# Sparse graph attention on one core: another order of the tiles, and gathers that wait slot by slot for room

## The chip, the core and the metric

The kernel runs on one core of a Trainium2 chip. The core has five engines that run side by side, each through its own queue of instructions in order: TensorE (PE), VectorE (DVE), ScalarE (ACT), GpSimd (POOL) and SyncE (SP). They wait for each other by semaphores. DMA transfers are issued by SP, ACT and POOL and run on sixteen DMA engines that all queues share. The metric is the device time of one launch in microseconds.

## The reference

```python
adj = jnp.maximum(adjacency_matrix, jnp.eye(n))          # 4096 x 4096, 0/1, about two ones per row
keys = jnp.einsum('nj,hjk->hnk', node_matrix, Wks)       # 8 heads of 64, node_matrix 4096 x 256
queries = jnp.einsum('nj,hjk->hnk', node_matrix, Wqs)
values = jnp.einsum('nj,hjk->hnk', node_matrix, Wvs)
atts = jnp.einsum('hqk,hmk->hqm', queries, keys) / key_dim ** 0.5
atts = jax.nn.softmax(atts - 1e+16 * (1.0 - adj)[None, :, :], axis=-1)
y = jnp.einsum('hqm,hmk,hko->qo', atts, values, Wo)
out = _layernorm(x + y, axis=-1)
```

Since a node has few neighbours, the kernel never builds the 4096 x 4096 attention. It finds each node's neighbours, gathers their rows of keys and values and works on those alone.

## The kernel before

**First phase.** The 32 adjacency tiles (128 rows of 4096 numbers, 2 MB each) are loaded by SP in four pieces each. TensorE packs a tile into one PSUM bank (`pack`, L599 and L602); VectorE picks the largest keys out of it (`largest`, L1003) and, every four tiles, decodes them into lists of neighbours. Beside this, TensorE projects x into keys and values (L623), and ScalarE stores them as a table in DRAM, `kv_table`, one row of 1024 numbers per node. The nodes of the first 16 adjacency tiles are sorted by their number of neighbours; so are those of the second 16 later. Sorted, 128 nodes at a time make a tile of the second phase.

**Second phase.** 32 such tiles are worked through, 16 from each half. Tile number `i` of a half has a fixed number of slots, `CAPS[i]` = 12, 5, 5, 4, 4, 4, 3, 3, 3, 3, 2, 2, 2, 2, 2, 1: one for each neighbour its nodes can have. `ORDER` says in which order the tiles are taken; below, "tile t" is the one at place t of `ORDER`. Per tile:

- GpSimd: `fetch(t)` issues one indirect DMA per slot, `arena<-kv_table,near` (L547), 128 rows of 4 KB; then `fetch_x`, the gather of the tile's own x rows two places ahead (L535), and `give(t - 7)`, which scatters finished rows to the output (L554) and waits for `normed`.
- TensorE: `turned` (L667) transposes the x rows, `query` (L679) projects them, `accumulate` (L698, four transposing matmuls per slot, counted by the semaphore `pv_ps`) adds the weighted values up, `project_sum` (L711, L714) makes the output rows. Step v runs `query(v + 2)`, `turned(v + 3)`, `pack` of a late adjacency tile, `accumulate(v - 1)`, `project_sum(v - 1)`.
- VectorE: `score` (L1172 multiplies, L1175 sums, up to six slots at once), `soften` (six small steps, L1189 to L1211), `weigh` (L1224, up to four slots at once). Step v runs `score(v)`, `soften(v)`, `weigh(v - 1)`, then `scan` of a late adjacency tile.
- ScalarE: the exponentials (`weights`, L870), its share of the weighing (L880, eight instructions a slot; `SHARE` is 4 slots of a 12-slot tile, 2 of five, 1 of four, three or two, none from place 28 on), the copy of the sums (L888) and the norm (L899 to L905), in the order weights(v), weigh(v - 1), turned(v + 3), copies(v - 1), norm(v - 2).

**Where the phases overlap.** The last eight adjacency tiles, 24 to 31, are packed and scanned one per step in steps 0 to 7 of the second phase. They use two buffers in turn, so adjacency tile 26 can be loaded when 24 is packed, and so on; `itself` (L974) on VectorE waits for each to land. TensorE's step 0 turns x(3) ahead of packing adjacency tile 24. At step 9 (`SORT_AT`) VectorE sorts the second half (`send_to_places`) and only then scores tile 9.

**Room for the gathers.** The gathered rows lie in an arena of 25 slots, and 8 more from place 12 on (those of the adjacency buffers). `rooms()` gives each tile a run of neighbouring slots, those that were used longest ago, and the number of the accumulate that must be over before they may be overwritten: the latest over all its slots. `fetch` waits once for that number, ahead of the tile's first gather.

```python
            a = min(range(n - c + 1), key=lambda a: (max(user[a:a + c]), a))
            plan.append((a, max(user[a:a + c]) + 1))
```

Of the kernel before, what the change touches and what calls it, by code (L numbers as in the profile page):

```python
# [6 lines left out]
def graph_attention_resnorm_kernel(nc, x, adj, wks, wqs, wvs, wo, out):  # L7
# [32 lines left out]
    GT = 16  # L40
# [3 lines left out]
    LIMITS = [(0, 1, 12), (1, 3, 5), (3, 6, 4), (6, 10, 3), (10, 15, 2), (15, 16, 1)]  # L44


    ORDER = [15, 12, 7, 13, 3, 10, 2, 9, 11, 0, 14, 5, 4, 8, 1, 6] + [GT + i for i in (2, 11, 12, 8, 4, 3, 10, 13, 1, 0, 5, 6, 14, 9, 7, 15)]
    CAP = [CAPS[i % GT] for i in ORDER]
    EARLY = GT
    BETWEEN = 8  # L50
# [15 lines left out]
    def rooms():  # L66

        user = [-1] * (SLOTS + MORE)
        plan = []
        for t, c in enumerate(CAP):  # L70
            n = SLOTS + MORE if t >= MORE_FROM else SLOTS
            a = min(range(n - c + 1), key=lambda a: (max(user[a:a + c]), a))
            plan.append((a, max(user[a:a + c]) + 1))
            user[a:a + c] = [t] * c
        return plan

    ROOM = rooms()

    def scanned_from(slot):
# [34 lines left out]
    with ctx:  # L114
# [3 lines left out]
        def sem(name):  # L118
            return ctx.enter_context(nc.semaphore(name))
# [138 lines left out]
        pv_ps = sem("pv_ps")  # L258
# [124 lines left out]
        def gathered(t):  # L383

            return arena[:, ROOM[t][0]:ROOM[t][0] + CAP[t], :]
# [28 lines left out]
        def unpacked(engine, t):  # L414

            engine.wait_ge(adj_used, sum(e <= t for e in BY_PE))
            if any(e <= t for e in BY_DVE):
                engine.wait_ge(adj_used_dve, sum(e <= t for e in BY_DVE))
# [57 lines left out]
        def _(pool):  # L476
# [50 lines left out]
            def fetch_x(t):  # L527

                place = ORDER[t]
                pool.wait_ge(near_ok, t // GT + 1)  # L530
# [7 lines left out]
            def fetch(t):  # L538

                place = ORDER[t]  # L540
                if SCANNED[t]:
                    unpacked(pool, SCANNED[t] - 1)
                if ROOM[t][1]:
                    pool.wait_ge(pv_ps, ROOM[t][1])
                for a in range(CAP[t]):

                    nc.gpsimd.indirect_dma_start(gathered(t)[:, a, :], None, kv[:, :],  # L547
                                                 bass.IndirectOffsetOnAxis(ap=near[:, place, 1 + a:2 + a], axis=0),
                                                 bounds_check=N - 1, oob_is_err=False).then_inc(kv_in[t % RING], 16)

            def give(t):

                pool.wait_ge(normed, t + 1)
                nc.gpsimd.indirect_dma_start(out[:, :], bass.IndirectOffsetOnAxis(ap=near[:, ORDER[t], 0:1], axis=0),  # L554
                                             joined_sb[:, t % RESULTS, :], None).then_inc(given[t % RESULTS], 16)
# [12 lines left out]
            for t in range(T + LAG):  # L568
                if t < T:
                    fetch(t)  # L570
                while asked <= ahead(t):
                    fetch_x(asked)
                    asked += 1
                if t >= LAG:
                    give(t - LAG)
# [382 lines left out]
        def _(dve):  # L958
# [219 lines left out]
            def soften(t):  # L1178
# [3 lines left out]
                if now:  # L1182
# [6 lines left out]
                    nc.vector.scalar_tensor_tensor(out=l, in0=l, scalar=SCALE,  # L1189
                                                   in1=mask[:, ORDER[t], 0:c].unsqueeze(2).to_broadcast([P, c, H]),  # L1190
                                                   op0=ALU.mult, op1=ALU.add).then_inc(masked, 1)
# [133 lines left out]
```

## Time and profile before

| | |
|---|---|
| Time, median of 3 runs | 498.43 us (496.92 to 499.63) |
| Time of the profiled execution | 498.1 us |
| Its span, first to last instruction | 496.3 us |
| TensorE matmuls busy | 412.0 us (83%) |
| VectorE busy | 320.5 us (65%) |
| GpSimd busy | 222.7 us (45%) |
| ScalarE busy | 198.7 us (40%) |
| 114 gathers of keys and values on GpSimd (L547) | 124.1 us busy, 74.5 us idle ahead of them |
| Bytes moved by DMA | 150.20 MB, 303 GB/s over the span |

The first phase fills the DMA engines; the second runs from about 193 us, when GpSimd issues the first gather, to the end. A timeline row gives start and length of an instruction (or of a run of like ones, with their count), and in brackets how long its engine stood idle before it and what ended that. A row with `128x3072` is six slots of a 12-slot tile, `128x2560` a 5-slot tile, `128x2048` four slots, and so on, which is how a row is put to its tile.

### The profile page before, as it was taken

To read this page: it belongs to the slowest core of one execution; us is meant where nothing else is said; L and a number is where in the kernel's file an instruction comes from. 1 tells how busy PE (TensorE), PEld (TensorE's weight loads), DVE (VectorE), ACT (ScalarE), POOL (GpSimd) and SP (SyncE) were. 2 spreads that over 40 slices of the span, in tenths; PEclk is the share of its full clock that TensorE was granted. 3 is DMA by queue.
4 is the path that set the end of the run, shared out by engine and by line. 5 is a ranking of instruction groups with operands and counts; after the bars stand their busy time and mean duration, and the time that the engine had idled before them with its cause. 6 is when DMAs were issued, how large, how long until landed. Compare 5 with 4: busy or idle time off the path is not lost.

```text
span 496.3 us, 5840 instructions
## 1 busy us (share of the span) xinstructions
PE 412.0 (83%) x1634; PEld 241.7 (49%) x1634; DVE 320.5 (65%) x812; ACT 198.7 (40%) x647; POOL 222.7 (45%) x230
## 2 busy tenths in 40 slices
PE   5799899868999996867969963799999993579990
PEld 2233333323444441334536652477777772457880
DVE  1016151240599952834899969999999964999920
ACT  2222222121234430122434710397778763168650
POOL 4000000000057213776304777277787777788420
PEclk9999999996999997796998988599999997769996
DMA  9999999989999999999998467387778786566400
GB/s 276 385 413 407 411 411 411 393 290 412 411 398 387 408 391 414 404 404 407 405 377 317 164 197 242 117 260 256 239 250 284 249 274 229 187 210 197 161 32 24
DMA packets 54545, 150.20 MB, mean 303 GB/s; under 512 B 14654, under 2 KB 19518, under 8 KB 54512
## 3 DMA queue, kind: packets, MB, share of 16 engines
q1 hardware_dynamic: 25376, 69.35, 36.4%
q0 software_dynamic: 20064, 59.62, 34.9%
q10 hardware_dynamic: 9072, 20.84, 10.8%
q8 instruction: 15, 0.25, 0.2%
q14 instruction: 18, 0.15, 0.1%
HBM read 137.50 MB, written 21.11 MB: 320 GB/s over the span
## 4 chain that ended last, share of the span: by engine, by line
PE 35%; SPq 16%; DMA 16%; DVE 11%; POOL 9%; issue 8%; ACT 3%; POOLq 0%; DVEq 0%
DMA arena<-in_adj_dram 12%; SPq L439 12%; PE bank L623 10%; PE bank L698 6%; PE bank L714 6%; POOL arena L547 6%; PE bank L599 4%; PE bank L679 4%; DVE row L1172 3%; PE bank L711 3%; SPq L448 3%; DVE lg L1175 2%; ACT arena L880 2%; DMA row_x<-in_x_dram,near 2%; POOL out_dram L554 2%
## 5 line engine op out<-in xcount | busy, mean ns | idle before, releaser
L547 POOL DMA_INDIRECT arena<-kv_table,near x114 | 124.1, 1088 | 74.5 <-issue 44.0
L623 PE MATMUL bank<-w,xT 128*128 128x512 f32 x256 | 117.9, 605 | 1.7 <-DMA w<-in_L_gnn_Wks_dram 1.7
L1003 DVE MAX8 keys<-bank 128x8 int32<-128x128 f32 x112 | 24.9, 285 | 102.3 <-PE bank L602 102.3
L599 PE MATMUL bank<-arena,digit 128*128 128x512 bf16 x224 | 60.9, 417 | 29.0 <-POOL arena L511 15.3
L880 ACT ACTIVATE arena<-arena,pr 128x64 f32<-128x64 f32 x296 | 73.3, 335 | 0.0
L1172 DVE TENSOR_TENSOR row<-arena,bank 128x1024 f32<-128x1024 f32 (+4 forms) x32 | 64.4, 2013 | 13.4 <-DMA arena<-kv_table,near 12.2
L623 PEld LDWEIGHTS bank<-w,xT 128*128 128x128 f32 x256 | 47.4, 195 | 50.2 <-issue 49.6
L838 ACT COPY row<-bank 128x512 f32<-128x512 f32 x64 | 37.5, 586 | 72.9 <-PE bank L623 71.8
L698 PE MATMUL bank<-ident,arena 128*128 128x128 f32 x456 | 61.6, 290 | 6.1 <-DVE arena L1224 5.7
L1175 DVE TENSOR_REDUCE lg<-row 128x16 f32<-128x1024 f32 (+4 forms) x32 | 64.6, 2020 | 1.1
L714 PE MATMUL bank<-wo_sb,oT_sb 128*128 128x256 f32 x256 | 62.7, 388 | 0.0
L698 PEld LDWEIGHTS bank<-ident,arena 128*128 128x128 f32 x456 | 55.0, 150 | 10.4 <-issue 8.6
L511 POOL TENSOR_SCALAR_AFFINE_SELECT arena<-arena 128x128 f32<-128x128 f32 x16 | 4.8, 303 | 113.1 <-DMA arena<-in_adj_dram 113.1
L599 PEld LDWEIGHTS bank<-arena,digit 128*128 128x128 bf16 x224 | 21.2, 101 | 68.0 <-POOL arena L511 23.2
L714 PEld LDWEIGHTS bank<-wo_sb,oT_sb 128*128 128x128 f32 x256 | 46.3, 190 | 11.3 <-ACT oT_sb L888 6.1
L679 PE MATMUL bank<-w,row 128*128 128x512 f32 x80 | 40.6, 632 | 12.4 <-DVE row L1172 11.9
L554 POOL DMA_INDIRECT out_dram<-joined_sb,near x32 | 36.3, 1133 | 29.7 <-ACT joined_sb L905 22.7
L1224 DVE TENSOR_TENSOR arena<-arena,pr 128x1536 f32<-128x1536 f32 (+3 forms) x32 | 44.9, 1409 | 1.0
L888 ACT COPY oT_sb<-bank 128x512 f32<-128x512 f32 x32 | 18.8, 586 | 59.3 <-PE bank L698 59.3
L535 POOL DMA_INDIRECT row_x<-in_x_dram,near x32 | 32.4, 1013 | 18.2 <-issue 9.2
L829 ACT COPY xT<-bank 128x256 f32<-128x256 f32 x32 | 11.9, 372 | 59.3 <-PE bank L610 53.0
L516 POOL DMA_INDIRECT order_table<-rec,rank x16 | 18.6, 1162 | 20.6 <-DVE rank L1084 16.0
(103 smaller groups left out, 402.3 us busy)
## 6 DMA issues: line engine op xcount, KB each, us to landing
arena<-in_adj_dram SPq DMA_DIRECT2D x128, 512.0 KB, 18.4
kv_table<-row ACTq DMA_DIRECT2D x32, 512.0 KB, 8.2
row_x<-in_x_dram ACTq DMA_DIRECT2D x31, 128.0 KB, 6.6
arena<-kv_table,near POOLq DMA_INDIRECT x114, 5.3
w<-in_L_gnn_Wks_dram SPq DMA_DIRECT2D x2, 256.0 KB, 4.2
w<-in_L_gnn_Wvs_dram SPq DMA_DIRECT2D x2, 256.0 KB, 5.1
w<-in_L_gnn_Wqs_dram SPq DMA_DIRECT2D x2, 256.0 KB, 17.3
wo_sb<-in_L_gnn_Wo_dram SPq DMA_DIRECT2D x1, 512.0 KB, 7.2
```

The lines of the kernel that those rows point to most:

```text
L439: sp.dma_start(adj_buffer(t)[:, m], adj_t[t, :, m]).then_inc(adj_in[BUFFER[t]], 16)
L547: nc.gpsimd.indirect_dma_start(gathered(t)[:, a, :], None, kv[:, :], bass.IndirectOffsetOnAxis(ap=near[:, place, 1 + a:2 + a], axis=0), bo ...
L554: nc.gpsimd.indirect_dma_start(out[:, :], bass.IndirectOffsetOnAxis(ap=near[:, ORDER[t], 0:1], axis=0), joined_sb[:, t % RESULTS, :], None ...
L599: last = nc.tensor.matmul(packed_ps, digit[:, k, :], halves[:, k * BANK:(k + 1) * BANK, 1], start=(k == 0), stop=False)
L623: last = nc.tensor.matmul(banks[KV + 2 * (n % 2) + j][:], xT[:, n % 2, c, :], w[:, c, j * HK:(j + 1) * HK], start=(c == 0), stop=(c == DC ...
L679: last = nc.tensor.matmul(banks[Q_PS + n % 2][:], x_turned(t)[:, c, :], w[:, c, 2 * HK:], start=(c == 0), stop=(c == DC - 1))
L698: last = nc.tensor.matmul(banks[OT_PS[t % 2]][:, k * P:(k + 1) * P], v[:, a, HK + k * P:HK + (k + 1) * P], ident[:], start=(a == 0 and k = ...
L714: last = nc.tensor.matmul(y_ps_of(t), oT_sb[:, k, :], wo_sb[:, k, :], start=False, stop=(k == HC - 1))
L880: last = nc.scalar.activation(part, part, ACT.Copy, scale=pr[:, t % SIDES, a, h:h + 1])
L1172: nc.vector.tensor_tensor(prod[:, 0:b - a, :], k[:, a:b, :], q.unsqueeze(1).to_broadcast([P, b - a, HK]), ALU.mult).then_inc(products, 1)
L1175: nc.vector.tensor_reduce(lg[:, s, a:b, :], prod[:, 0:b - a, :].rearrange("p c (h k) -> p c h k", h=H), AX.X, ALU.add).then_inc(scores, 1)
L1224: nc.vector.tensor_tensor(val4[:, a:b], val4[:, a:b], p, ALU.mult).then_inc(weighted, 1)
```

## The change

Two things are edited. `ORDER` has another order of the sixteen tiles in each half. And `rooms()` keeps, for each tile, the number of the accumulate for each slot by itself (of runs whose latest use is equally old it now prefers the one with the smaller sum); `fetch` waits ahead of a slot's gather, for the largest number met so far, when that is more than what it waited for already.

```diff
-    ORDER = [15, 12, 7, 13, 3, 10, 2, 9, 11, 0, 14, 5, 4, 8, 1, 6] + [GT + i for i in (2, 11, 12, 8, 4, 3, 10, 13, 1, 0, 5, 6, 14, 9, 7, 15)]
+    ORDER = [15, 2, 13, 3, 12, 7, 5, 9, 6, 11, 0, 14, 4, 8, 1, 10] + [GT + i for i in (2, 12, 4, 8, 11, 0, 13, 1, 3, 5, 6, 7, 14, 10, 9, 15)]
...
-            a = min(range(n - c + 1), key=lambda a: (max(user[a:a + c]), a))
-            plan.append((a, max(user[a:a + c]) + 1))
+            a = min(range(n - c + 1), key=lambda a: (max(user[a:a + c]), sum(user[a:a + c]), a))
+            plan.append((a, [e + 1 for e in user[a:a + c]]))
...
-                if ROOM[t][1]:
-                    pool.wait_ge(pv_ps, ROOM[t][1])
                 for a in range(CAP[t]):
+                    left = max(ROOM[t][1][:a + 1])
+                    if left and (a == 0 or left > max(ROOM[t][1][:a])):
+                        pool.wait_ge(pv_ps, left)
```

By `CAPS`, the slots of the tiles at places 0 to 31 are

- before: 1, 2, 3, 2, 4, 2, 5, 3, 2, **12**, 2, 4, 4, 3, 5, 3, then 5, 2, 2, 3, 4, 4, 2, 2, 5, **12**, 4, 3, 2, 3, 3, 1
- now: 1, 5, 2, 4, 2, 3, 4, 3, 3, 2, **12**, 2, 4, 3, 5, 2, then 5, 2, 4, 3, 2, **12**, 2, 5, 4, 4, 3, 3, 2, 2, 3, 1

The first 12-slot tile goes from place 9 to 10, the second from 25 to 21. Each half has 57 slots in both. By `rooms()` the accumulates that the first 12-slot tile waits for were, for its twelve slots, 1, 2, 2, 3, 3, 3, 4, 4, 5, 5, 5, 5 in count (so `pv_ps` at 5 ahead of all); now they are 2, 3, 3, 4, 4, 4, 4, 5, 5, 6, 6, 6, each ahead of its own slot.

On GpSimd, at the start of the second phase (`row_x` are the x gathers, the last one here x(3); `arena<-kv_table` the slot gathers of tiles 0 and 1):

```order
 L535 DMA row_x<-in_x_dram,near 128x256 x2
-L547 DMA arena<-kv_table,near 128x1024
+L548 DMA arena<-kv_table,near 128x1024
 L535 DMA row_x<-in_x_dram,near 128x256
-L547 DMA arena<-kv_table,near 128x1024 x2
+L548 DMA arena<-kv_table,near 128x1024 x5
 L535 DMA row_x<-in_x_dram,near 128x256
```

Three more slot gathers now stand ahead of x(3).

On GpSimd, the first 12-slot tile, before (in brackets the semaphores that an instruction waits for; `adj_used` tells that an adjacency buffer is free, `pv_ps` counts accumulates):

```order
L554 DMA out_dram<-joined_sb,near 4096x256 [waits normed]
L547 DMA arena<-kv_table,near 128x1024 [waits pv_ps,adj_used_dve,adj_used]
L547 DMA arena<-kv_table,near 128x1024 x11
L535 DMA row_x<-in_x_dram,near 128x256 [waits xqT_ps,near_ok]
L554 DMA out_dram<-joined_sb,near 4096x256 [waits normed]
```

One wait stands ahead of all twelve gathers. And the same place now:

```order
L555 DMA out_dram<-joined_sb,near 4096x256 [waits normed]
L548 DMA arena<-kv_table,near 128x1024 [waits pv_ps,adj_used_dve,adj_used]
L548 DMA arena<-kv_table,near 128x1024 [waits pv_ps]
L548 DMA arena<-kv_table,near 128x1024
L548 DMA arena<-kv_table,near 128x1024 [waits pv_ps]
L548 DMA arena<-kv_table,near 128x1024 x3
L548 DMA arena<-kv_table,near 128x1024 [waits pv_ps]
L548 DMA arena<-kv_table,near 128x1024
L548 DMA arena<-kv_table,near 128x1024 [waits pv_ps]
L548 DMA arena<-kv_table,near 128x1024 x2
```

The twelve gathers are now split by five waits. Behind them stand x(12) and give(3), as x(11) and give(2) stood before.

## Rows read from the trace of the kernel before

**Rows 1.** Windows: start:end, length, busy (count) by engine, PEclk, DMA share, GB/s
```profile
331.40:407.70 76.30, 75.90 (x390) 57.18 (x390) 69.72 (x109) 58.00 (x219) 59.84 (x55) 1.00 0.78 259
```

**Rows 2.** GpSimd timeline: start, length, line, operation, [idle before <-releaser]
```profile
265.32 1.34 POOL L547 DMA_INDIRECT arena<-kv_table,near  x1 [21.17 <-PE bank L698]
...
339.89 1.02 POOL L547 DMA_INDIRECT arena<-kv_table,near  x1 [0.30 <-issue]
...
370.34 2.01 POOL L547 DMA_INDIRECT arena<-kv_table,near  x1 [0.31 <-issue]
...
460.76 1.02 POOL L547 DMA_INDIRECT arena<-kv_table,near  x1 [0.30 <-issue]
```

**Rows 3.** VectorE timeline, same columns
```profile
225.44 0.29 DVE L974 TENSOR_TENSOR arena<-arena,ident 128x128 f32<-128x128 f32 x1 [8.65 <-DMA arena<-in_adj_dram]
...
244.57 0.29 DVE L974 TENSOR_TENSOR arena<-arena,ident 128x128 f32<-128x128 f32 x1 [1.81 <-DMA arena<-in_adj_dram]
...
301.34 3.35 DVE L1172 TENSOR_TENSOR row<-arena,bank 128x3072 f32<-128x3072 f32 x1
...
304.72 3.35 DVE L1175 TENSOR_REDUCE lg<-row 128x48 f32<-128x3072 f32 x1
...
358.61 2.81 DVE L1172 TENSOR_TENSOR row<-arena,bank 128x2560 f32<-128x2560 f32 x1
...
369.73 1.76 DVE L1224 TENSOR_TENSOR arena<-arena,pr 128x1536 f32<-128x1536 f32 x1
...
407.73 2.82 DVE L1172 TENSOR_TENSOR row<-arena,bank 128x2560 f32<-128x2560 f32 x1 [4.53 <-DMA arena<-kv_table,near]
...
422.25 3.36 DVE L1172 TENSOR_TENSOR row<-arena,bank 128x3072 f32<-128x3072 f32 x1 [7.23 <-DMA arena<-kv_table,near]
...
444.31 4.49 DVE L1224 TENSOR_TENSOR arena<-arena,pr 128x2048 f32<-128x2048 f32 x2
...
472.57 1.76 DVE L1224 TENSOR_TENSOR arena<-arena,pr 128x1536 f32<-128x1536 f32 x1
```

**Rows 4.** TensorE timeline, same columns
```profile
207.06 0.44 PE L667 MATMUL bank<-ident,row_x 128*128 128x128 f32 x2 [0.33 <-DMA row_x<-in_x_dram,near]
...
424.11 0.69 PE L667 MATMUL bank<-ident,row_x 128*128 128x128 f32 x2 [9.82 <-DMA row_x<-in_x_dram,near]
...
453.22 0.66 PE L698 MATMUL bank<-ident,arena 128*128 128x128 f32 x4 [0.15 <-ACT arena L880]
...
481.45 1.97 PE L714 MATMUL bank<-wo_sb,oT_sb 128*128 128x256 f32 x8
```

**Rows 5.** Chain that ended last: start, length, what; gathers and adjacency
```profile
197.98 9.03 DMA row_x<-in_x_dram,near
...
210.67 14.75 DMA arena<-in_adj_dram
...
420.08 2.10 DMA arena<-kv_table,near
```

**Rows 6.** DMA queues over 215 to 258 us: packets, MB, share of 16 engines
```profile
q1 hardware_dynamic: 2555, 9.30, 54.3%
q0 software_dynamic: 2496, 8.15, 48.1%
```

**Rows 7.** ScalarE timeline, columns as in group 2
```profile
316.60 0.28 ACT L870 ACTIVATE pr<-lg 128x96 f32<-128x96 f32 x1 [27.39 <-DVE lg L1207]
```

**Rows 8.** Chain of the same run: one tile on TensorE
```profile
340.57 1.75 PE bank L698 x16
342.32 0.87 PE bank L711 x4
343.18 1.80 PE bank L714 x8
344.99 1.72 PE bank L679 x4
346.70 0.22 PE bank L667 x2
```

## The prediction

> **Words.** A tile is named by its place in ORDER, 0 to 31; its slots are its rows of keys and values per node (12, 5, 4, 3, 2 or 1). x(t) is the gather of its own x rows, give(t) its scatter of results, accumulate(t) TensorE's sum over its slots (L698).
>
> **What bounds the kernel now.** The window view first, then one timeline per engine, then the chain. From 331 to 408 us both TensorE (75.9 of 76.3 us) and VectorE (69.7) are full [rows 1]; GpSimd, which issues the gathers, does not look like a limit there. It lags all the same. Its timeline [rows 2] shows it standing still for 21.17 us before the first gather of tile 9 (the 12-slot tile, which waits for all its room: accumulate(4), at 265.3) although slots of that room had been free for longer (it is that of tiles 0 to 4). It reaches tile 16 at 339.89 and tile 31 at 460.76 without a wait between, so from 331 on gathers arrive at GpSimd's own pace. VectorE shows who pays [rows 3]: it is full until tile 24, waits 4.53 us for that tile's gathers, then 7.23 us for tile 25's, the second 12-slot tile: 11.76 us. Behind that TensorE idles 9.82 us, waits for ScalarE's share of tile 25's weighing until 453.88 (453.22 + 0.66), and from there has no gap to its end at 483.42 [rows 4]. So the end is set by a late 12-slot tile with six tiles behind it. The first stretch is bound otherwise: VectorE waits for adjacency tiles, 8.65 us at 225.44 and 1.81 at 244.57 [rows 3].
>
> **The change, part by part.**
>
> *1. Three slots more ahead of the sort.* Tiles 1 to 8 held 2,3,2,4,2,5,3,2 slots and now 5,2,4,2,3,4,3,3. Tile 1's gathers stand ahead of x(3) in GpSimd's queue, and TensorE turns x(3) before it packs adjacency tile 24. Before, x(3) was issued at 197.98 and took 9.03 us [rows 5]; TensorE began at 207.06, released by it [rows 4]; that pack frees the buffer for the load that lands at 210.67 + 14.75 = 225.42 and ends VectorE's 8.65 us. Three gathers more at 1.32 us each (1.02 and the 0.30 between two, at 339.89 [rows 2]) put x(3) some 3.9 us later, and with it that load and, through the two adjacency buffers, the ones behind. Bounds: 0, if the load catches up while the adjacency queue has the DMA engines to itself, and 7.8, if each gather ahead costs twice its issue, as where two queues share [rows 6]. I take 3.9: nothing else was queued on the adjacency side there. The extra work of tiles 1 to 4 on VectorE (2 score slots at 1.08, 3 weighing slots at 0.56, some 3.9 us; prices below) and the later start on tile 1 (about 4 us) lie under waits of 8.65 and more; nothing is added for them. After the last of these waits (244.57 before) tiles 5 to 8 have one score slot more and one weighing slot less: +0.5. Adjacency tile 31 now loads while the gathers of the 12-slot tile run: 0 to 2 us, I take 1. The first score behind the sort, at 301.34 before [rows 3], so begins 3.9 + 0.5 + 1.0 = 5.4 us later, at 306.7. Bounds: 0.5 and 10.
>
> *2. Tiles 9 to 15.* They hold 30 slots, not 33, and the weighings in this stretch 20 VectorE slots, not 21. Prices: a score's multiply takes 3.35 us for six slots and 2.81 for five [rows 3], 0.54 a slot, and the reduction behind it as much (3.35 at 304.72): 1.08 for both. A weighing takes 4.49 for eight, 0.56 a slot. Before, the stretch was 358.61 - 301.34 = 57.27; now 57.27 - 3 x 1.08 - 0.56 = 53.5. Tile 16 is scored from 306.7 + 53.5 = 360.2.
>
> *3. Room by slot, and GpSimd's lead.* Tile 10 (12 slots) now starts when accumulate(1) is done and is held by accumulate(5) for its last three slots only; the 21.17 us become shorter waits within it. What is queued behind those waits: x(12), give(3) and all later gathers, and their readers (score 10 and on) sit behind the sort at 306, some 20 us after the last of the twelve (265.3 + 12 x 1.42 = 282, before). The added waits are free there. Then GpSimd is held anew: give(8), ahead of tile 16's gathers, needs norm(8), which ScalarE runs after the exponentials of tile 10, that is after its twelve slots are scored. Before, tile 9's exponentials ended a wait of 27.39 us at 316.60 in the same manner [rows 7]. I place give(8) at 331 (score of tile 10 from 310, 4 x 3.35 us; exponentials, accumulate(9), copy and norm, some 7 us) and tile 16's gathers at 332, 8 us ahead of 339.89. Bounds for that lead: 0 and 20.
>
> *4. The second 12-slot tile, from place 25 to 21.* GpSimd before took 460.76 - 339.89 = 120.9 us for 85 instructions, 1.42 each. To the end of tile 21's gathers it has 28 gathers, 5 x and 5 give: 38 x 1.42 = 54, so 386 and, with the 2.10 us that the twelfth gather took to land at 420.08 [rows 5], 388. VectorE reaches tile 21 after tiles 16 to 20 (16 score slots, 10 weighing slots, and 1.28 us a tile for the small steps: 17.3 + 5.6 + 6.4 = 29), at 389. A tie; no wait is added, 0 to 4 is kept for the range. The 1.28 is from before: tile 16's score to the end of tile 25's weighing is 448.80 - 358.61 - 11.76 = 78.4 us; less 45 x 1.08 and 28 x 0.56, 14.1 is left for 11 tiles. The 11.76 us of waits are gone. Its room needs accumulate(14), done by then.
>
> One row bears on GpSimd's pace. The gather at 370.34 took 2.01 us, where 1.02 is usual [rows 2]; VectorE ran a weighing of 1.76 us, both inputs in SBUF, from 369.73 [rows 3]. The Trainium skill, page "SBUF — State Buffer", section "Who interferes with whom", says that such an instruction and a GpSimd instruction that reads SBUF exclude each other for a whole instruction. The trace agrees in kind, with about 1 us lost of 1.76. With a full 1.76 for each of five such weighings, tile 21 would land at 392 and the time would be 3 us more. The sum stays with the measured 1.42.
>
> *5. The tail.* From tile 16's score to the end of weighing 21: 30 score slots, 19 weighing slots, 7 tiles: 32.4 + 10.6 + 9.0 = 52.0, so 412.2. TensorE ends accumulate(21) 5.1 us after that, as it did for tile 25 (448.80 to 453.88), for ScalarE weighs four slots of it: 417.3. From there it is the bound. Per tile it takes 0.87 + 1.80 for the projections, 0.44 a slot (1.75 for four) and 1.72 + 0.22 for a query and a turn [rows 8]. Check on before: 7 x 2.67 + 16 x 0.44 + 2 x 1.94 = 29.6 after 453.88, that is 483.4, as seen. Now: 11 x 2.67 + 29 x 0.44 + 6 x 1.94 = 53.8, so 471.1. The other way round: VectorE's work from tile 16 on is the same set of sixteen tiles, 474.33 - 358.61 - 11.76 = 104.0 (its last weighing ends at 472.57 + 1.76), so 464.2, and 7 us for the last two tiles on TensorE: 471. Both paths meet; neither hides a gain from the other.
>
> Sum: 471.1 against 483.4, 12.3 us less. The profiled execution took 498.1 (span 496.3), 0.3 under the median of 498.43; 498.1 - 12.3 = 485.8. Forecast 486.
>
> **Rivals.**
> *A. The change doesn't do what it says: GpSimd gets no lead.* If x(17) and give(8) hold it until 339.89, room by slot buys nothing, for the gathers are early until then anyway. Tile 21 lands at 339.9 + 54 + 2 = 396, VectorE waits 7 us: 492 to 493. For it: the 27.39 us wait, which now comes a tile later. Against: after that wait GpSimd had nothing else to stop for up to 460.76.
> *B. Adjacency starved; the slower case.* More gathers run beside adjacency tiles 27 to 31, and the sort waits for the last. Now a 2.1 MB tile takes 9.7 us (9.30 MB in 43 us [rows 6]), and five of them behind 229.3 (225.42 + 3.9) end at 278, about when VectorE asks for the last. If each took the 14.75 us that the last piece of the one landing at 225.42 needed [rows 5], they would end at 303: 25 us more than forecast, 511. It turns the sign from 12.7 us a tile on (five times 3.0 is what the forecast gains and 2.5). Against it: gathers were already queued throughout that window, and the two queues moved 9.30 and 8.15 MB [rows 6]. The Trainium skill, page "DMA: Bandwidth & Descriptors", section "Queues, rings and completion order", says that each DMA engine takes turns between the queues that have work. By that rule a longer gather queue takes no larger share, and the trace agrees with 54.3% to 48.1%.
> *C. Nothing moves.* TensorE, not the gathers, bounds 331 to 408 [rows 1]; if it lags further because small tiles cost it more than VectorE, the 11.76 us come back as TensorE time: 498. Against: from accumulate(11) at 340.57 [rows 8] its work to the end, by the prices of part 5, is 21 x 2.67 + 76 x 0.44 + 16 x 1.94 = 120.6, 461; it had 22 us to spare.
> *D. Better.* The load chain loses nothing (part 1 near 0.5): 481.
>
> **How the numbers follow.** Chances: forecast 0.58 (481 to 490), A 0.20, B 0.08, C 0.07, D 0.07. The range runs from D to just past A: 480 to 495. About 0.5% (2.5 us) is what a measurement of this kernel can tell from no change: faster 0.85, same 0.07, slower 0.08.
>
> **What would show it.** Right: the 21.17 us wait split into pieces of a few us ahead of tile 10's slots; x(3)'s landing and the pack behind it some 4 us later; the first score after the sort near 307; no VectorE wait for gathers over 4 us after 360; TensorE without a gap from accumulate(21), near 417, to its end near 471. Wrong: the sort past 314, a wait of VectorE ahead of tile 21 over 5 us, or a new wait of GpSimd between tiles 16 and 21.

## The result, and the profile after

The changed kernel takes 493.56 us (median of 4 runs, 493.02 to 495.34; the kernel before beside it 499.03): a ratio of 0.9889 (95% interval 0.9848 to 0.993), 5.5 us less where 12.3 were forecast. The profiled execution took 493.02 us, its span is 491.2.

GpSimd's timeline after (columns as in [rows 2]):

```profile
269.17 1.75 POOL L548 DMA_INDIRECT arena<-kv_table,near  x1 [2.00 <-PE bank L699]
277.36 0.99 POOL L548 DMA_INDIRECT arena<-kv_table,near  x1 [5.15 <-PE bank L699]
287.62 1.22 POOL L548 DMA_INDIRECT arena<-kv_table,near  x1 [4.06 <-PE bank L699]
...
328.76 1.00 POOL L535 DMA_INDIRECT row_x<-in_x_dram,near  x1 [6.17 <-PE bank L668]
334.28 1.29 POOL L555 DMA_INDIRECT out_dram<-joined_sb,near  x1 [4.52 <-ACT joined_sb L906]
335.88 1.90 POOL L548 DMA_INDIRECT arena<-kv_table,near  x1 [0.30 <-issue]
...
457.16 1.31 POOL L548 DMA_INDIRECT arena<-kv_table,near  x1 [0.30 <-issue]
```

The 21.17 us ahead of the 12-slot tile's gathers [rows 2] are now two pieces of 2.00 and 5.15 us, with another 4.06 ahead of tile 11. But x(17) and give(8) then hold GpSimd for 6.17 and 4.52 us, and tile 16's gathers begin at 335.88, not at 339.89: a lead of 4.0 us (3.3 counted from each kernel's first gather, as in the table below). From there GpSimd again runs without a wait, to 457.16 where it had been 460.76.

VectorE's timeline after:

```profile
281.32 0.29 DVE L975 TENSOR_TENSOR arena<-arena,ident 128x128 f32<-128x128 f32 x1 [4.18 <-DMA arena<-in_adj_dram]
...
308.42 1.22 DVE L1173 TENSOR_TENSOR row<-arena,bank 128x1024 f32<-128x1024 f32 x1
...
361.83 2.81 DVE L1173 TENSOR_TENSOR row<-arena,bank 128x2560 f32<-128x2560 f32 x1
...
390.82 3.35 DVE L1173 TENSOR_TENSOR row<-arena,bank 128x3072 f32<-128x3072 f32 x1
...
409.62 4.49 DVE L1225 TENSOR_TENSOR arena<-arena,pr 128x2048 f32<-128x2048 f32 x2
...
453.05 1.22 DVE L1173 TENSOR_TENSOR row<-arena,bank 128x1024 f32<-128x1024 f32 x1 [1.02 <-DMA arena<-kv_table,near]
...
460.59 1.75 DVE L1173 TENSOR_TENSOR row<-arena,bank 128x1536 f32<-128x1536 f32 x1 [3.01 <-DMA arena<-kv_table,near]
```

Against [rows 3]: the wait for adjacency tile 31 is new (4.18 us at 281.32), and the first score after the sort comes at 308.42, not 301.34. The second 12-slot tile, scored at 390.82, waits for nothing; the 11.76 us are gone. In their place stand two waits for the gathers of small tiles at the end, 1.02 us (place 29) and 3.01 us (place 30).

TensorE's timeline after:

```profile
211.80 0.44 PE L668 MATMUL bank<-ident,row_x 128*128 128x128 f32 x2 [3.83 <-DMA row_x<-in_x_dram,near]
...
414.30 5.40 PE L699 MATMUL bank<-ident,arena 128*128 128x128 f32 x48
...
459.01 1.04 PE L699 MATMUL bank<-ident,arena 128*128 128x128 f32 x8
...
466.36 1.94 PE L699 MATMUL bank<-ident,arena 128*128 128x128 f32 x8 [3.65 <-DVE arena L1225]
...
476.46 1.97 PE L715 MATMUL bank<-wo_sb,oT_sb 128*128 128x256 f32 x8
```

And windows of its last stretch (columns as in [rows 1]):

```profile
466.00:470.00 4.00, 3.64 (x15) 3.38 (x16) 3.63 (x20) 1.56 (x6) 0.00 (x0) 0.62 0.01 2
470.00:478.00 8.00, 8.00 (x46) 6.86 (x45) 0.00 (x0) 4.24 (x13) 1.92 (x2) 1.00 0.09 33
```

TensorE ends accumulate(21) at 419.70 (414.30 + 5.40), has no gap up to 462.7, then stands still for 3.65 us, since VectorE came late. The work behind that gap runs slowly: eight transposes in 1.94 us, where they took 1.04 at 459.01. The granted clock between 466 and 470 was 0.62 in the mean, so some 3 of these 4 us went at its lower level of 1.2 GHz; from 470 on it was 1.00 again. The chain that ended last shows why VectorE was late (start, length, what):

```profile
448.74 0.96 POOL row_x L535
...
450.01 1.04 POOL out_dram L555
...
451.35 1.57 POOL arena L548
...
453.22 1.00 POOL arena L548
...
454.54 5.98 DMA arena<-kv_table,near
460.59 1.76 DVE row L1173
...
464.99 1.24 DVE arena L1225
...
466.36 1.94 PE bank L699 x8
```

From 424 to 454 the chain is GpSimd's own queue; shown are its last steps, an x gather, a scatter and tile 30's three gathers one after the other. The last of them lands 5.98 us after its issue; the twelfth gather of the tile in [rows 5] had landed in 2.10.

### The profile page after: what moved, and what is told of

The parts are those of the page before. It is cut to its first block, busy times and chain, and to the rows that moved or that the text cites. A ratio compares the mean times of both kernels' runs of the same rounds, so it can differ in the third digit from the quotient of the medians.

```text
span 491.2 us, 5829 instructions
## 1 busy us (share of the span) xinstructions
PE 410.5 (84%) x1623; PEld 240.3 (49%) x1634; DVE 320.2 (65%) x812; ACT 198.3 (40%) x647; POOL 220.8 (45%) x230
## 4 chain that ended last, share of the span: by engine, by line
DVE 25%; DMA 22%; PE 18%; SPq 17%; issue 9%; POOL 5%; ACT 1%; POOLq 0%; DVEq 0%; ACTq 0%
DMA arena<-in_adj_dram 14%; SPq L439 12%; DVE row L1173 8%; DVE lg L1176 8%; PE bank L624 7%; PE bank L600 4%; POOL arena L548 3%; DMA row_x<-in_x_dram 3%; SPq L448 3%; DMA row_x<-in_x_dram,near 2%; PE bank L699 2%; DMA kv_table<-row 2%; PE bank L715 2%; POOL out_dram L555 1%; DMA arena<-kv_table,near 1%
## 5 line engine op out<-in xcount | busy, mean ns | idle before, releaser
L624 PE MATMUL bank<-w,xT 128*128 128x512 f32 x256 | 118.0, 605 | 2.3 <-DMA w<-in_L_gnn_Wks_dram 2.3
L600 PE MATMUL bank<-arena,digit 128*128 128x512 bf16 x213 | 59.2, 422 | 29.5 <-POOL arena L511 11.7
L699 PE MATMUL bank<-ident,arena 128*128 128x128 f32 x456 | 58.7, 282 | 10.7 <-DVE arena L1225 9.8
L699 PEld LDWEIGHTS bank<-ident,arena 128*128 128x128 f32 x456 | 52.2, 145 | 14.8 <-issue 12.7
L555 POOL DMA_INDIRECT out_dram<-joined_sb,near x32 | 33.9, 1059 | 40.2 <-ACT joined_sb L906 33.5
L680 PE MATMUL bank<-w,row 128*128 128x512 f32 x80 | 38.8, 608 | 2.2 <-DVE row L1173 1.8
L680 PE MATMUL bank<-w,xT 128*128 128x512 f32 x40 | 22.7, 697 | 8.0 <-DVE row L1173 7.5
```

The lines of the kernel that those rows point to most:

```text
L600: last = nc.tensor.matmul(packed_ps, digit[:, k, :], halves[:, k * BANK:(k + 1) * BANK, 1], start=(k == 0), stop=False)
L624: last = nc.tensor.matmul(banks[KV + 2 * (n % 2) + j][:], xT[:, n % 2, c, :], w[:, c, j * HK:(j + 1) * HK], start=(c == 0), stop=(c == DC ...
L680: last = nc.tensor.matmul(banks[Q_PS + n % 2][:], x_turned(t)[:, c, :], w[:, c, 2 * HK:], start=(c == 0), stop=(c == DC - 1))
L699: last = nc.tensor.matmul(banks[OT_PS[t % 2]][:, k * P:(k + 1) * P], v[:, a, HK + k * P:HK + (k + 1) * P], ident[:], start=(a == 0 and k = ...
```

## The experiments

Profiles differ by up to 4 us in when the second phase begins (GpSimd's first gather of keys and values, 191.2 to 195.0), whatever the kernel. The table counts from that gather: to the first score behind the sort, to tile 16's first gather, and to the end of TensorE's last matmul. Each is the difference of two times of the kernel's timelines.

| kernel | median us | ratio to before (95%) | first score | tile 16's gathers | TensorE's end |
|---|---|---|---|---|---|
| before | 498.4 to 499.3 | 1 | 108.6 | 147.1 | 290.8 |
| changed | 493.56 | 0.9889 (0.9848 to 0.993) | 116.3 | 143.8 | 286.4 |
| after_again (changed) | 494.9 | 0.9905 (0.9873 to 0.9938) | 116.7 | 144.1 | 286.7 |
| slots_alone | 499.95 | 1.0017 (0.9981 to 1.0053) | 110.6 | 150.4 | 293.8 |
| order_alone | 489.62 | 0.9814 (0.9765 to 0.9864) | 110.7 | 140.4 | 284.4 |
| tile10_whole | 492.37 | 0.9857 (0.9824 to 0.989) | 113.5 | 143.2 | 285.9 |
| x_early | 490.74 | 0.9844 (0.9793 to 0.9895) | 111.1 | 138.6 | 282.9 |
| x_early_adj31 | 490.21 | 0.9812 (0.9774 to 0.985) | 109.9 | 139.6 | 281.1 |
| order_x_early | 488.3 | 0.976 (0.9725 to 0.9796) | 109.4 | 136.9 | 281.2 |
| x_early_lag8 | 489.32 | 0.98 (0.9763 to 0.9838) | 113.6 | 136.6 | 283.2 |
| gives_out | 487.87 | 0.9782 (0.974 to 0.9824) | 116.1 | 142.5 | 280.9 |
| order_x_gives_out | 482.22 | 0.9666 (0.9633 to 0.9699) | 109.8 | 137.2 | 274.6 |
| old_new | 498.04 | 0.9981 (0.9955 to 1.0008) | 110.0 | 149.8 | 292.3 |
| new_old | 494.73 | 0.9909 (0.9875 to 0.9942) | 116.2 | 143.7 | 289.0 |

The theory at the outset: GpSimd's pace bounds the tail, and the second phase starts late besides. Its rivals: the tail is TensorE's own work; the adjacency chain alone sets the time.

### Is it GpSimd's pace that bounds the tail? (gives_out)

gives_out leaves out the scatters of tiles 8 to 23, so their rows of the output are not written; the waits ahead of them stay.

```diff
             def give(t):
                 pool.wait_ge(normed, t + 1)
+                if 8 <= t <= 23:
+                    return
...
-                    act.wait_ge(given[r], 16 * (t // RESULTS))
+                    act.wait_ge(given[r], 16 * sum(not 8 <= e <= 23 for e in range(r, t, RESULTS)))
```

> The changed kernel with the scatters of results 8 to 23 left out (their rows of the output are not written; the waits ahead of them stay), so 16 of GpSimd's instructions of 1.34 us fewer from 335 on. Theory 1 (GpSimd's pace bounds the tail): VectorE's waits of 1.02 (453.05) and 3.01 us (460.59) for gathers are gone, and TensorE's 3.65 us at 466.36 with them; TensorE ends near 473 to 474, not 478.4: 488 to 489. Theory 2 (TensorE's own work on the small tiles bounds the tail, VectorE's waits lie beside it): 493, within 1 us of the changed kernel.

TensorE's timeline of gives_out:

```profile
412.95 5.40 PE L701 MATMUL bank<-ident,arena 128*128 128x128 f32 x48
...
470.02 1.97 PE L717 MATMUL bank<-wo_sb,oT_sb 128*128 128x256 f32 x8
```

The time falls to 487.87, TensorE's end from 286.4 to 280.9 us after the first gather; VectorE has no wait for gathers over 0.6 us left. From the end of accumulate(21), 412.95 + 5.40 = 418.35, TensorE now needs 53.6 us to its last projection's end (470.02 + 1.97); in the changed kernel it needs 58.7 (414.30 + 5.40 to 476.46 + 1.97). The difference is the gap of 3.65 us and the slow stretch behind it. Nothing on VectorE or TensorE reads what the scatters write. ScalarE does wait for them by the code, but no such wait stands among its waits in the changed kernel's trace. Nor do the gathers land sooner for it: those issued from 395 to 460 us took 5.4 us to land in the median in the changed kernel and 5.3 in gives_out. What changed for the tail is that GpSimd has 16 instructions less: its last gather is issued 248.7 us after its first (439.85 - 191.20), not 265.0 (457.16 - 192.12). Theory 1 stands, theory 2 falls.

### What is room by slot worth? (slots_alone, order_alone, tile10_whole)

slots_alone has the old `ORDER` with the new `rooms()` and `fetch`. order_alone has the new `ORDER` and one wait a tile:

```diff
-                    left = max(ROOM[t][1][:a + 1])
-                    if left and (a == 0 or left > max(ROOM[t][1][:a])):
+                    left = max(ROOM[t][1])
+                    if left and a == 0:
                         pool.wait_ge(pv_ps, left)
```

> The old order, with the waits for room slot by slot. Theory 1: the 21.17 us before tile 9's gathers become pieces and those end some 14 us earlier, but x(16), x(17) and give(8) stop GpSimd again, and tile 16's gathers begin at 335 to 340 as before: 496 to 499, no change from the kernel before (498). Theory 2: the lead stays, tile 25's gathers come 8 us or more earlier, and VectorE's 11.76 us of waiting shrink to under 4: 490 or less.

> The new order, with one wait ahead of a tile's gathers as before. In the changed kernel the twelve gathers of tile 10 ended at 281, after three pieces of waiting, the last ending at 277.36; with one wait they begin there and end near 293, and tile 11's (from 287.62 in the changed kernel) begin at 296, 8 us later. Behind that GpSimd stood still for 3.02 (317.67, give 7), 6.17 (328.76, x(17)) and 4.52 us (334.28, give 8), 13.7 in all. Theory 1: these waits take the 8 us up, tile 16's gathers begin near 336 as in the changed kernel, and the time is the same, 493.5 (0 to 1 more). Theory 2, that room by slot is what gives GpSimd its lead: its gathers are 8 us later to the end, and since they end the last waits of VectorE, the time is 6 to 8 us more, 500.

The new preference in `rooms()` moves no tile to other slots in either order, so the two runs part the order from the waits. GpSimd ahead of tiles 14 and 15, in the kernel before:

```profile
320.87 1.02 POOL L547 DMA_INDIRECT arena<-kv_table,near  x1 [7.82 <-PE bank L698]
...
331.39 1.02 POOL L547 DMA_INDIRECT arena<-kv_table,near  x1 [1.21 <-PE bank L698]
```

The waits for the same accumulates in slots_alone, now ahead of tile 14's last gather and of tile 15's, and VectorE there:

```profile
321.80 0.99 POOL L548 DMA_INDIRECT arena<-kv_table,near  x1 [10.33 <-PE bank L699]
...
332.80 1.01 POOL L548 DMA_INDIRECT arena<-kv_table,near  x1 [7.73 <-PE bank L699]
```

```profile
411.15 2.82 DVE L1173 TENSOR_TENSOR row<-arena,bank 128x2560 f32<-128x2560 f32 x1 [6.29 <-DMA arena<-kv_table,near]
...
425.10 3.35 DVE L1173 TENSOR_TENSOR row<-arena,bank 128x3072 f32<-128x3072 f32 x1 [6.63 <-DMA arena<-kv_table,near]
```

With the old order room by slot brings nothing (1.0017). The time saved at tile 9 is spent at tiles 14 and 15, which need the room of accumulates that lie behind the sort, tile 15 that of the 12-slot tile itself (10.33 and 7.73 us, where they were 7.82 and 1.21 before); tile 16's gathers are no earlier, and VectorE's two waits for tiles 24 and 25 stand at 6.29 and 6.63 us. Theory 1.

order_alone came out below both theories, at 489.62; theory 1, no change, was the nearer one. Its GpSimd:

```profile
274.52 2.13 POOL L548 DMA_INDIRECT arena<-kv_table,near  x1 [17.75 <-PE bank L699]
```

The loads of adjacency tile 31 tell why it is faster. The rows below are the summary of its four pieces (line 439, issued between 261 and 268 us), from issue to landing. The kernel before:

```profile
L439 SPq DMA_DIRECT2D arena<-in_adj_dram x4: 341/432/433, 261.4 to 262.8; - x4
...
DMA to landing us min/median/max: 4.2/6.1/7.3
```

The changed kernel:

```profile
L439 SPq DMA_DIRECT2D arena<-in_adj_dram x4: 340/432/433, 266.5 to 267.8; - x4
...
DMA to landing us min/median/max: 6.7/10.2/13.5
```

And order_alone:

```profile
L439 SPq DMA_DIRECT2D arena<-in_adj_dram x4: 340/432/433, 264.1 to 265.5; - x4
...
DMA to landing us min/median/max: 5.0/6.4/9.5
```

Before, GpSimd stood still up to 265.32, over the first part of this load, and the slowest piece landed 7.3 us after its issue. With room by slot the gathers of the 12-slot tile are already queued and landing just then: 13.5 us, and VectorE, with it the sort, waits. slots_alone shows the same in the old order: 12.5 us, and a wait of 3.86. In order_alone GpSimd's wait is whole again (17.75 us at 274.52), the load takes 9.5, VectorE has no such wait, and the first score behind the sort comes at 110.7 us instead of 116.3. Everything that follows the sort is earlier, norm(8) and the turn that x(17) waits for too, so that GpSimd, though it began tile 10 later, runs from there without a wait and reaches tile 16 sooner (140.4, not 143.8).

tile10_whole puts the whole wait at the 12-slot tiles only:

```diff
-                    left = max(ROOM[t][1][:a + 1])
-                    if left and (a == 0 or left > max(ROOM[t][1][:a])):
+                    left = max(ROOM[t][1][:a + 1]) if CAP[t] < 12 else max(ROOM[t][1])
+                    if left and (a == 0 or (CAP[t] < 12 and left > max(ROOM[t][1][:a]))):
```

> The changed kernel with one wait ahead of all gathers for the two 12-slot tiles only (places 10 and 21); the others keep room by slot. Theory 1 (the cost of room by slot sits at tile 10, whose gathers run beside the load of adjacency tile 31): that load takes 9 to 10 us instead of 13.4, VectorE has no wait of 3 to 4 us for it, the first score after the sort comes some 111 us after GpSimd's first gather (110.7 in order_alone, 116.3 and 116.7 in the two profiles of the changed kernel), 489 to 491. Theory 2 (it is the split waits of the other tiles, or chance): 494.

The load took 7.6 us and VectorE's wait for it is gone, as expected, but the first score came at 113.5, and the time, 492.37, lies between the two theories; its interval overlaps that of the changed kernel. In this profile VectorE's waits for earlier adjacency tiles were longer (13.1 us in sum against 11.4 in order_alone). So: room by slot lengthens the load of tile 31 and delays the sort, that is shown; that it costs the whole 4 to 5 us between the changed kernel and order_alone is not. It gains nothing in either order.

### The first phase (x_early, x_early_adj31)

```diff
-            for t in range(2):
+            for t in range(4):
                 fetch_x(t)
                 asked += 1
             rows_stored()
```

x_early_adj31 also has, ahead of a tile's gathers:

```diff
+                if t == 10:
+                    pool.wait_ge(adj_in[BUFFER[T - 1]], USES[T - 1] * PARTS * 16)
```

> The changed kernel, with x(2) and x(3) issued ahead of GpSimd's 6.67 us wait for the stored rows (192.12), where they cost nothing. Theory 1 (the late x(3) delays the sort and, through GpSimd's waits for x(17) and give(8), the whole rest): TensorE turns x(3) near 208.0, not at 211.80; the adjacency load behind it and the first score after the sort come 3 to 5 us earlier (304 to 305, not 308.4), tile 16's gathers near 332, the end 3 to 5 us earlier: 489 to 490. Theory 2 (the adjacency loads are bound by the DMA engines that they share with the gathers, whatever their start): the sort ends near 308 as it does now, 493.5.

> The changed kernel (room by slot) with x(2) and x(3) early, and one wait more on GpSimd: tile 10's gathers wait until adjacency tile 31 has landed. Theory 1 (what room by slot costs is the shared DMA engines during that load and nothing else): the load takes 7 to 8 us (7.33 before, where no gather ran beside it; 13.40 in x_early), no wait of VectorE for it, first score after the sort some 110 us after the first gather, 487 to 488, as order_x_early. Theory 2 (the load is slow for another reason): it takes 13 us as in x_early, GpSimd loses its lead besides, 491 or more.

GpSimd's x(3) in x_early, and its 12-slot tile in x_early_adj31:

```profile
184.62 0.94 POOL L535 DMA_INDIRECT row_x<-in_x_dram,near  x1 [0.30 <-issue]
```

```profile
276.98 1.02 POOL L550 DMA_INDIRECT arena<-kv_table,near  x1 [20.83 <-DMA arena<-in_adj_dram]
```

And there the load of adjacency tile 31:

```profile
L439 SPq DMA_DIRECT2D arena<-in_adj_dram x4: 341/433/1267, 265.0 to 267.2; - x4
...
DMA to landing us min/median/max: 5.0/6.2/8.8
```

x(3) leaves the path, the sort comes 5 us earlier (111.1) and TensorE's end 3.5 (282.9): theory 1, and 490.74 against the 489 to 490 expected. In x_early_adj31 the load of tile 31 takes 8.8 us instead of 13.4, so what slowed it were the gathers beside it. The first score is 1.2 us earlier than in x_early and TensorE's end 1.8; the time, 490.21, cannot be told from x_early's. That the gathers slow this load is shown; what it is worth at the end stays open: 1.8 us by these two profiles and 2.0 to 2.3 by those of order_alone and the changed kernel, 0.5 and 4 to 5 by the medians of the same pairs.

The Trainium skill, page "DMA: Bandwidth & Descriptors", section "Queues, rings and completion order", says that each DMA engine takes turns between the queues that have work. The trace agrees: from 270 to 275 us in the changed kernel the loads took 52.1% of the DMA engines' time and the gathers 49.5%, while from 266 to 270 in order_alone it was 91.5% and 6.1%. The slowest piece of tile 31 took 7.3 to 9.5 us in the kernel before, order_alone, tile10_whole and x_early_adj31, where GpSimd stood back, and 12.5 to 13.6 where it did not. (In order_x_gives_out it took 11.1, though GpSimd stood back: gathers issued earlier still had 49.0% of the engines from 262 to 266.) The rival B of the prediction drew on that rule, but held the load on the queues to be unchanged by the edit; for tile 31 it was not, since hardly any gathers had been moving as its load began (0.5% of the engines from 262 to 266 in the kernel before).

### Is it the scatters' waits? (x_early_lag8)

```diff
-    LAG = 7
+    LAG = 8
```

> The changed kernel with x(2) and x(3) early, and each scatter of results one place later in GpSimd's order (LAG 8, not 7), so that give(8) stands behind tile 16's gathers. Theory 1 (GpSimd's lead is lost at the scatters, 2.36, 5.62 and 1.23 us of waiting from 313 to 341 in x_early, and its pace then bounds the tail): tile 16's gathers begin 5 to 6 us earlier, near 325, VectorE's waits for gathers of 1.11 and 0.99 us at 432 and 449 and the one behind are gone: 486 to 487. Theory 2 (x(17) and x(18), which wait for TensorE's turns, hold GpSimd instead, or the tail is TensorE's): 490.

GpSimd:

```profile
327.88 1.00 POOL L535 DMA_INDIRECT row_x<-in_x_dram,near  x1 [8.89 <-PE bank L668]
```

The waits for norms are gone, but x(17) waits for TensorE's turn instead (8.89 us), x(18) for 1.86 at 346.54: tile 16's gathers begin at 136.6, two us earlier than in x_early. The first score came 2.5 us later in this profile, and the time is the same within the intervals. Theory 2: another wait takes the place.

### Which half gives the gain? (old_new, new_old)

old_new has the old order in the first half and the new one in the second; new_old the reverse; both have room by slot.

> The old order in the first half, the new one in the second, room slot by slot. Theory 1 (the end follows GpSimd, which is held in the first half until about 339 whatever the sort does): the first score after the sort near 302.4, 6 us earlier than in the changed kernel, tile 16's gathers near 338 to 340, the last gather near 459 to 461 against 457.2 in the changed kernel: 494 to 497. Theory 2 (the end follows the sort, so VectorE): 6 us under the changed kernel, 487.

> The new order in the first half, the old one in the second, room slot by slot. Theory 1 (the gain comes through GpSimd's lead from the first half, 3 to 4 us at tile 16, and old_new lost it): tile 16's gathers 144 us after the first gather of all (147.1 before), tile 25's land near 421, VectorE waits some 8 us for tiles 24 and 25 instead of 11.76, TensorE ends 4 us earlier than before: 494 to 495. Theory 2 (the gain comes from the earlier place of the second 12-slot tile): 498 to 500.

VectorE's waits at the second 12-slot tile, place 21 in old_new and 25 in new_old:

```profile
396.17 3.35 DVE L1173 TENSOR_TENSOR row<-arena,bank 128x3072 f32<-128x3072 f32 x1 [7.24 <-DMA arena<-kv_table,near]
```

```profile
420.26 3.35 DVE L1173 TENSOR_TENSOR row<-arena,bank 128x3072 f32<-128x3072 f32 x1 [6.18 <-DMA arena<-kv_table,near]
```

The second half's order alone gains nothing that can be measured (498.04): with GpSimd at tile 16 only after 149.8 us, VectorE, which is early here, waits 7.24 us at the big tile's earlier place. This is also a miss of the expectation, 494 to 497, on the slow side. The first half's order alone gives 494.73, nearly what the change gives, though the sort is as late as in the changed kernel (116.2): GpSimd's lead is there (143.7), and VectorE's wait shrinks to 6.18 us. So by the times most of the gain comes through GpSimd's lead; by TensorE's end in these single profiles it is 1.8 us of 4.4, so the share is not settled. The lead itself comes from where tiles 14 and 15 find room: by `rooms()` they need accumulate(8) and accumulate(9) in the old order, which made GpSimd wait 10.33 and 7.73 us in slots_alone, and in the new one only accumulate(7), ahead of the sort, and none; that this is the reason is read from the waits and `rooms()`, and no run changes it alone. The earlier big tile adds 2.6 us of TensorE's end (289.0 to 286.4) and nothing that the times can tell.

### A version that beats both (order_x_early), and what bounds it (order_x_gives_out, after_again)

order_x_early is order_alone with x_early's edit; order_x_gives_out leaves the sixteen scatters out of it; after_again is the changed kernel itself.

> The changed kernel once more, on one chip with the three below. Theory 1 (room by slot costs what order_alone gained: twelve gathers beside the load of adjacency tile 31, which took 13.50 us from issue to landing of its last piece with them and 9.49 in order_alone): 493 to 494, 3 to 4 us above order_alone's 489.6. Theory 2 (chips differ by that much): 490.

> The new order, one wait ahead of a tile's gathers, and x(2) and x(3) issued ahead of the wait for the stored rows. Theory 1 (the two losses of the first phase, x(3) and the load of adjacency tile 31, add up): the first score after the sort, 302.4 in order_alone, comes 3 to 4 us earlier, no wait for adjacency tile 31, tile 10's gathers begin near 271 and GpSimd runs from there without a wait: 486. Theory 2 (adjacency loads, at some 10 us a tile, are bound by the DMA engines): what x(3) saves returns as a longer wait for a later adjacency tile: 489 to 490.

> order_x_early with the scatters of results 8 to 23 left out as in gives_out (their rows of the output are not written). Theory 1 (GpSimd, which runs without a pause from tile 10's gathers at 274 to its last gather, is what bounds order_x_early): VectorE's waits for gathers after 430 and TensorE's 3.62 us at 462 are gone, 483. Theory 2 (it is bound by TensorE and the sort by now): 488.

after_again, 494.9 us, confirms the changed kernel's time on the chip of the later runs. order_x_early takes 488.3 us, 2.4% less than before, with its interval below that of the changed kernel. The two repairs don't add up in the sort (109.4, only 1.3 before order_alone): of VectorE's three waits for adjacency tiles in order_alone (5.10, 4.41 and 1.93 us) x(3) takes the first away, and 5.69, 3.59 and 0.98 us stand at later ones, much as theory 2 said; the time lies above theory 1's 486 and under theory 2's 489. VectorE still waits for small tiles, 0.75 us at 437.69, 0.77 at 448.78 and, the longest:

```profile
456.57 1.75 DVE L1173 TENSOR_TENSOR row<-arena,bank 128x1536 f32<-128x1536 f32 x1 [3.21 <-DMA arena<-kv_table,near]
```

Without sixteen of GpSimd's instructions it takes 482.22, and TensorE's tail from accumulate(21) is 53.8 us:

```profile
406.35 5.71 PE L701 MATMUL bank<-ident,arena 128*128 128x128 f32 x48
...
463.90 1.97 PE L717 MATMUL bank<-wo_sb,oT_sb 128*128 128x256 f32 x8
```

(406.35 + 5.71 = 412.06 to 463.90 + 1.97 = 465.87.) So GpSimd's pace is what still holds the best version, by some 6 us.

## Why the prediction was wrong in size

TensorE ended at 478.43 (476.46 + 1.97), not at 471.1: 7.3 us late, and the time is 7.6 above the forecast of 486. 493.56 lies in the range, and it is near rival A's 492 to 493 only by chance: A's mechanism (no lead, 7 us of waiting at tile 21) didn't happen. By steps:

- **1. x(3) and the sort.** TensorE turned x(3) 4.7 us later (211.80 against 207.06), 3.9 forecast: right. The load of adjacency tile 31 beside the gathers was taken at 1 us, bounds 0 to 2; VectorE waited 4.18. Mis-sized, and beyond its bounds. Part of the two came back in the sort, whose first wait for TensorE fell from 2.95 to 0.45 us, so that the first score came at 308.42, forecast 306.7.
- **2. Tiles 9 to 15.** 308.42 to 361.83 is 53.4 us, forecast 53.5: right.
- **3. Room by slot and the lead.** The split of the wait was right, and x(17) and give(8) stopped GpSimd anew, as said. "The added waits are free there" was wrong: the earlier gathers slowed the load that the sort waits for. The lead was 4.0 us, not 8 (bounds 0 to 20), and it came from the order, not from the room by slot: order_alone has more of it. The prediction never counted what GpSimd waited for between tiles 9 and 16 before, 7.82 and 1.21 us at tiles 14 and 15; against rival A it even said that GpSimd had nothing to stop for after ScalarE's wait, which ended at 316.60, and both of these end behind that.
- **4. The race of gathers and scores.** GpSimd's pace was right (121.3 us for 85 instructions from 335.88 to 457.16, 1.43 each), and so was the tie at tile 21: no wait. **This is the step that failed:** the race was held against one tile, the big one, and "no wait is added" was carried to all tiles behind it. Carried on, with its own price of GpSimd and VectorE's time as measured, it is lost: behind tile 21 GpSimd has 28 gathers, 9 x and 9 give up to tile 30's last gather, 46 x 1.42 = 65.3 us from 386, so 451.3; VectorE needs 42.4 us from the end of weighing 21 to tile 30's score (414.11 to 457.58, less the 1.02 wait), so 412.2 + 42.4 = 454.6. The gather would have had 3.3 us to land, and took 5.0 from the end of its instruction (5.98 from its start); the 2.10 of [rows 5], which held for tile 21 (2.1 again), is the landing of a gather that moved hardly any rows (last section). That is 1.7 us late already. Besides, tile 16's gathers came 3.9 us after the forecast's 332, and VectorE only 1.9 after its 412.2: 3.7 in all, and the two waits measured sum to 4.03.
- **5. The tail.** From tile 16's score to the end of weighing 21, 361.83 to 414.11, 52.3 us: forecast 52.0. From accumulate(21) on 53.8 were forecast for a TensorE without a gap; it took 58.7, since it had one, and 53.6 and 53.8 in the two kernels without sixteen scatters. The price was right, the condition was not met.

So of the 7.3 us, 2.4 stand at accumulate(21) (419.7 against 417.3, most of it from step 1) and 4.9 in the tail (step 4). The page "SBUF — State Buffer" of the Trainium skill, section "Who interferes with whom", says that a VectorE instruction with two SBUF inputs contends with a GpSimd instruction that reads SBUF, for a lock that only one holds at a time. The trace agrees row by row: of the 85 instructions of step 4, 13 took over 1.1 us, 1.44 to 2.31; each of them began beside a weighing and ended 0.84 to 0.91 us after the weighing's end (the gather at 360.76 took 2.03 and ended at 362.79; the weighing from 360.16 ended at 361.92). The other 72 took 1.00 in the mean. But the measured mean, 1.42 before and 1.43 now, holds these waits already, so the 3 us that step 4 weighed for them would have counted them twice; tile 21 was not late.

## What to carry to other kernels

Where one engine feeds another, follow the race to the last item, not to the biggest: with a fixed price per item (two further instructions a tile here, whatever its slots), small items at the end are where the feeder falls behind. Price the last step, the landing, on an item like the one that it stands for. An engine that waits early may be leaving the DMA engines to a transfer on the critical path; before a wait is split, see what loads in that time. And undo each part of a change by itself: here the order gave the gain, and the room by slot gave none.

## What was not expected of the hardware

The time from a gather's issue to its landing was 4.2 to 6.0 us for the small tiles at the end, with the DMA engines busy for 0.60 of the time (the stretch 440 to 456 of the changed kernel):

```profile
L548 POOL DMA_INDIRECT arena<-kv_table,near x7: 985/1021/1887, 439.5 to 454.5; - x7
...
DMA to landing us min/median/max: 4.2/4.7/6.0
```

Against this stood the 2.10 us of [rows 5]. In that run of twelve gathers (the kernel before, 405.69 to 420.08) the first seven took 4.8 to 6.2 us; behind them the times fell to 2.10. What the DMA engines moved fell with them. These are the windows 405 to 416 and 416 to 423:

```profile
DMA packets 945, 3.35 MB, mean 304 GB/s; under 512 B 128, under 2 KB 128, under 8 KB 945
...
DMA packets 1031, 0.78 MB, mean 112 GB/s; under 512 B 841, under 2 KB 841, under 8 KB 1031
```

Twelve gathers of 128 whole rows of 4 KB would be 6.3 MB; 4.1 were moved, 3.35 of it before 416. From 420 to 423, when the twelfth gather ran, 0.01 MB was moved in 326 packets, 324 of them under 512 bytes. With about two neighbours a node, few have a twelfth, so the last slots of a 12-slot tile hold hardly a row to fetch, and 2.10 us is the landing of such a gather, not of one that carries rows.

And a gap of 3.65 us on TensorE cost 5.1 us (58.7 against 53.6): the other 1.5 is what some 3 us at half the clock behind it cost.
